# DLRM tower: raw weights in places of their own, ids issued earlier, and another place for the last rows in TensorE's order

**Profile.** How to read it: one execution, slowest core, us unless ns; L and a number is a source line. 1 busy time by engine, 2 the same in 40 slices (tenths; PEclk the granted TensorE clock), 3 DMA queues, 4 the chain that set the end, 5 groups by cost and what they waited for, 6 DMA issues and landing times.

```text
span 391.2 us, 14346 instructions
## 1 busy us (share of the span) xinstructions
PE 335.7 (86%) x6231; PEld 312.3 (80%) x6231; DVE 254.7 (65%) x758; ACT 186.0 (48%) x269; POOL 267.6 (68%) x279
## 2 busy tenths in 40 slices
PE   0777598875299999899999999999999999999976
PEld 0666597765287998799888998899889987999875
DVE  4478899705641949566783969396929593875241
ACT  2245662463313664256534663377337642665252
POOL 5777778777777777777777777777777777770000
PEclk9878699995879999999999999999999999999999
DMA  6978683367522657354643665266526662540000
GB/s 157 209 203 227 149 154 103 96 185 142 125 68 57 203 100 129 86 186 101 118 111 104 182 111 125 69 211 117 125 59 214 114 130 64 198 109 14 6 2 0
DMA packets 35559, 47.58 MB, mean 122 GB/s; under 512 B 16959, under 2 KB 27735, under 8 KB 35497
## 3 DMA queue, kind: packets, MB, share of 16 engines
q1 hardware_dynamic: 26249, 28.83, 25.0%
q0 software_dynamic: 8704, 17.84, 24.0%
q10 hardware_dynamic: 544, 0.00, 0.1%
HBM read 37.46 MB, written 9.18 MB: 119 GB/s over the span
## 4 chain that ended last, share of the span: by engine, by line
PE 47%; DMA 21%; DVE 19%; SPq 7%; issue 4%; ACT 2%; DVEq 0%
DVE onehot L645 16%; PE dot_ps L437 11%; PE turned L410 9%; PE turned L412 8%; PE h_ps L466 6%; DMA work<-in_tbl_dram 6%; DMA idsb<-in_ids_t_dram 5%; SPq L276 4%; PE h_ps L467 4%; DMA gram<-work 4%; PE h_ps L468 4%; DMA before_weights<-in_tbl_dram 4%; DMA work<-in_W_top_dram 3%; PE turned L422 2%; PE h_ps L509 2%
## 5 line engine op out<-in xcount | busy, mean ns | idle before, releaser
L391 POOL DMA_INDIRECT emb<-in_tbl_dram,ids_sb x272 | 266.9, 981 | 84.3 <-issue 80.8
L645 DVE TENSOR_SCALAR onehot<-idsb,rowid 125x256 fp32r<-125x256 int32 x656 | 202.9, 383 | 60.6 <-DMA idsb<-in_ids_t_dram 39.1
L410 PE MATMUL turned<-onehot,tab_hi 125*128 125x256 f32 x656 | 177.7, 306 | 26.8 <-DVE tab_lo L623 15.4
L412 PE MATMUL turned<-onehot,tab_lo 125*128 125x256 f32 x656 | 169.5, 292 | 0.0
L410 PEld LDWEIGHTS turned<-onehot,tab_hi 125*128 125x128 f32 x656 | 131.3, 200 | 31.6 <-issue 19.4
L412 PEld LDWEIGHTS turned<-onehot,tab_lo 125*128 125x128 f32 x656 | 131.7, 201 | 0.0
L552 ACT COPY emb_t<-turned 128x512 f32<-128x512 f32 x64 | 81.3, 1281 | 0.0
L544 ACT COPY emb_t<-turned 128x256 f32<-128x256 f32 x75 | 51.6, 688 | 58.8 <-PE turned L412 58.8
L437 PE MATMUL dot_ps<-emb_t 128*27 128x27 f32 x4096 | 57.4, 193 | 5.4 <-issue 4.3
L437 PEld LDWEIGHTS dot_ps<-emb_t 128*27 128x27 f32 x4096 | 47.4, 105 | 17.3 <-issue 6.5
L422 PE MATMUL turned<-ident,emb 128*128 128x128 f32 x272 | 42.2, 278 | 6.3 <-DMA emb<-in_tbl_dram,ids_sb 3.2
(11 more groups left out here) (51 smaller groups left out, 195.5 us busy)
## 6 DMA issues: line engine op xcount, KB each, us to landing
idsb<-in_ids_t_dram SPq DMA_DIRECT2D x80, 125.0 KB
gram<-work SPq DMA_DIRECT2D x7, 864.0 KB
emb<-in_tbl_dram,ids_sb POOLq DMA_INDIRECT x272
gram<-work SPq DMA_DIRECT2D x7, 416.0 KB
work<-in_tbl_dram SPq DMA_DIRECT2D x6, 448.0 KB
work<-gram SPq DMA_DIRECT2D x77, 27.0 KB
before_weights<-in_tbl_dram SPq DMA_DIRECT2D x3, 448.0 KB
before_weights<-in_tbl_dram SPq DMA_DIRECT2D x1, 560.0 KB
```

Of the source, the lines that this page charges most:

```text
L391: nc.gpsimd.indirect_dma_start(out=emb[:, tile, n, :], out_offset=None, in_=tables[f], in_offset=bass.IndirectOffsetOnAxis(ap=ids_sb[:, T ...
L410: nc.tensor.matmul(bank[:, 0:MACRO], tab_hi[0:RP, CHUNK0[n] + k, :], onehot[0:RP, c % RING, :], start=(k == 0), stop=False)
L412: nc.tensor.matmul(bank[:, 0:MACRO], tab_lo[0:RP, CHUNK0[n] + k, :], onehot[0:RP, c % RING, :], start=False, stop=(k == KTS[n] - 1)).then_ ...
L645: nc.vector.tensor_scalar(onehot[0:RP, c % RING, :], idsb[0:RP, u % NIDS, :], rowid[KTS[n]][0:RP, k:k + 1], None, ALU.is_equal).then_inc(o ...
```

**Starting point.**

- time, median of 3 (lowest, highest): 392.86 us (392.7, 395.24)
- profiled execution: time, span: 393.05 us, 391.2 us
- granted TensorE clock, mean: 0.956
- PE busy: 335.7 us (86%)
- GpSimd (POOL) busy: 267.6 us (68%), 272 gathers, mean 981 ns
- VectorE busy: 254.7 us (65%)
- ScalarE busy: 186.0 us (48%)
- HBM read, written: 37.46 MB, 9.18 MB

**Reference program.**

```python
# ids (2048, 27), 27 tables of 1000 to 125000 rows x 128, dense_ctx (2048, 16)
e = stack([tbl_f[ids[:, f]] for f in range(27)], axis=1)      # (2048, 27, 128)
dot = einsum('bnd,bmd->bnm', e, e)                            # 27 x 27 products of each sample
z = dot.reshape(2048, 729)[:, tri_indices]                    # the 351 pairs i < j
h = concatenate([z, dense_ctx], axis=1)                       # (2048, 367)
h = maximum(h @ W_top1 + b_top1, 0)                           # (2048, 512)
h = maximum(h @ W_top2 + b_top2, 0)                           # (2048, 256)
y = h @ W_top3                                                # (2048, 1)
```

**Patch.** The raw weight parts get places of their own: the first stays in `work`, the other four lie where the activations `h1_hi` and `h1_lo` come later (`stage` goes). All five loads are issued in a row after the tables, with the wait of the first alone. The broadcast ids up to 8 units past the last early unit of macro 1 are issued before SyncE's first `products`. In the last macro TensorE's order changes: the four batches of rows of the second tile come among the dots of its first tile and the dense layers of the macro before, and the dots of the second tile come last.

```diff
-    BODY = [("H", 0), ("D", 0, 0, 0), ("H", 1), "E", ("C",), ("D", 0, 0, 1), ("H", 2), "E", ("D", 0, 1, 0), ("H", 3), "E", ("D", 0, 1, 1),
-            ("D", 1, 0, 0), ("G", 0), "E", ("D", 1, 0, 1), ("G", 1), "E", ("D", 1, 1, 0), ("S",), ("D", 1, 1, 1),
-            "U", "R", "U", "R", "U", "R", "U", "R", "U", "R", "U", "U", "R", ("Z",), "U", "R", "U", "R", "U", "R"]
+    HEAD = [("H", 0), ("D", 0, 0, 0), ("H", 1), "E", ("C",), ("D", 0, 0, 1), ("H", 2), "E", ("D", 0, 1, 0), ("H", 3), "E", ("D", 0, 1, 1),
+            ("D", 1, 0, 0), ("G", 0), "E", ("D", 1, 0, 1), ("G", 1), "E", ("D", 1, 1, 0), ("S",), ("D", 1, 1, 1)]
+    MIDDLE = ["U", "R", "U", "R", "U", "R", "U", "R", "U", "R", "U", "U", "R", ("Z",), "U", "R", "U", "R", "U", "R"]
+
+    MIDDLE_LAST = ["U", "R", "U", "R", "U", "R", "U", "R", "U", "R", "U", "U", "U", ("Z",), "U", "U"]
+    HEAD_LAST = [("D", 0, 0, 0), ("R", 1, 0), ("H", 0), ("D", 0, 0, 1), ("H", 1), ("D", 0, 1, 0), ("R", 1, 1), ("H", 2), ("D", 0, 1, 1),
+                 ("H", 3), ("R", 1, 2), ("G", 0), ("G", 1), ("S",), ("R", 1, 3),
+                 ("D", 1, 0, 0), ("D", 1, 0, 1), ("D", 1, 1, 0), ("D", 1, 1, 1)]
...
-    for mm in range(NM + 1):
-        STEPS += steps_of([x for x in BODY if mm < NM or x[0] in "HGS"], mm)
-    at = STEPS.index(("Z", NM - 1))
-    STEPS[at:at + 1] = [("T", n) for n in range((NF + 3) // 4)] + [("P", c) for c in range(len(ZC))]
-    STEPS = [x for x in STEPS if x not in (("C", 0), ("C", NM - 1))]
+    for mm in range(NM - 1):
+        STEPS += steps_of(HEAD + (MIDDLE if mm < NM - 2 else MIDDLE_LAST), mm)
+    STEPS += steps_of(HEAD_LAST, NM - 1)
+    STEPS += [("T", n) for n in range((NF + 3) // 4)] + [("P", c) for c in range(len(ZC))]
+    STEPS += steps_of([x for x in HEAD if x[0] in "HGS"], NM)
+    STEPS = [x for x in STEPS if x != ("C", 0)]
...
+        with nc.sbuf_tensor("before_layers", [P, H1C * 2 * MACRO], fp32) as held:
+            raw_weights = [held[:, 2 * H2 * n:2 * H2 * (n + 1)] for n in range(H1C * MACRO // H2)]
         h1_hi = sb("h1_hi", [P, H1C, MACRO], f32r)
         h1_lo = sb("h1_lo", [P, H1C, MACRO], f32r)
...
-        stage = sb("stage", [P, 2, 2 * H2], fp32)
...
-        parts = [work[:, H2_AT:H2_AT + 2 * H2], stage[:, 0, :], stage[:, 1, :]]
+        parts = [work[:, H2_AT:H2_AT + 2 * H2]] + raw_weights
...
             def load_weights(n):
-
-                if n < 3:
+                if n == 0:
+
                     sp.wait_ge(lo_done, NO)
-                else:
-                    sp.wait_ge(w_lo_done, n - 2)
...
-            for n in range(3):
+            for n in range(NW):
                 load_weights(n)
+
+            ids_upto(UNIT[1, EARLY - 1] + NIDS)
             for m in range(NM - 1):
                 products(m)
                 pairs(m)
                 if m > 0:
                     send(m - 1)
                 for n in range(EARLY if m == 0 else 0, NO):
-                    if m == 0 and 3 <= n - EARLY + 2 < NW:
-                        load_weights(n - EARLY + 2)
 
                     ids_upto(UNIT[m + 1, n] + NIDS)
```

More of the change, by code:

```diff
@@ L171, in dlrm_tower @@
         gram = [nc.dram_tensor(f"gram{n}", [P, BB * G], fp32).ap() for n in range(2)]
-        parts = [work[:, H2_AT:H2_AT + 2 * H2], stage[:, 0, :], stage[:, 1, :]]
+        parts = [work[:, H2_AT:H2_AT + 2 * H2]] + raw_weights
         W_PARTS = [(parts[c][0:w, 0:H1], w1_hi[0:w, c, :], w1_lo[0:w, c, :], w_top1[c * P:c * P + w, :]) for c, (_, w) in enumerate(ZC)]
-        W_PARTS += [(parts[c // 2], w2_hi[:, c:c + 2, :].rearrange("p c h -> p (c h)"), w2_lo[:, c:c + 2, :].rearrange("p c h -> p (c h)"),
+        W_PARTS += [(parts[NZ + c // 2], w2_hi[:, c:c + 2, :].rearrange("p c h -> p (c h)"), w2_lo[:, c:c + 2, :].rearrange("p c h -> p (c h)"),
                      w_top2[c * P:(c + 2) * P, :].rearrange("(c p) h -> p c h", p=P)) for c in range(0, H1C, 2)]
```

**Outcome.** Run time went up by 1.7%.

The changed kernel took 400.99 us (median of 4 executions, 398.85 to 402.32) where the kernel before took 394.05 us (median of 4, 392.7 to 397.54): ratio 1.0167, 95% interval 1.0117 to 1.0217. The forecast was 389.6 us. The profiled execution took 398.85 us, with a span of 397.0 us (before: 393.05 and 391.2).

A forecast was written before the change was run, and what follows sets the result against it. TensorE, almost never idle from 110 us, and GpSimd's back-to-back gathers were taken as bounds. About 3 us surviving, up to 1 us from shorter landing, minus some tenths: 392.9 - 3.3 = 389.6 us, range 385.0 to 392.6.

The forecast's parts named there:

- I expect nearly all of these 15 us to go: TensorE between 75 and 110 us: waits of 7.2 us for ids and 7.8 us for weights' low halves nearly vanish.
- Only about 3 us survive: Macro 6's last rows: moved 15 us earlier, TensorE would meet the gathers and wait, keeping about 3 us.
- The 35 gathers counted from 310 us: From 310 us: 8 + 8 + 19 gathers against the last macro's 34, putting macro 6's last gather near 310 us.
- So this second bound goes, and the 3 us reach the end: Last macro: last gather 351.7, transposes 357.2 us would bind; half the dots and macro 6's layers go ahead, saving 3 us.
- minus some tenths for layers that now stand with fewer dots between them: Last macro: layers with fewer dots between them take some tenths of a us off the gain.
- the rival: Weight burst slows GpSimd's issue by 3 us, last macro's bunched layers cost 2 us: about 397 us; slower by over 1% 0.04.

**Why the prediction was wrong.**

The main cause: the new place of the last macro's second tile in TensorE's order makes the kernel slower, and the earlier loads give nothing back because the gathers hold TensorE. With the new order alone the kernel took 402.7 us where the kernel before took 395.4 (ratio 1.0176, 1.0063 to 1.0289), the same loss as the full change (1.0167, 1.0117 to 1.0217). With the new loads alone it took 394.4 us (ratio 1.0003, 0.9959 to 1.0048).

**"I expect nearly all of these 15 us to go": half right.** TensorE's waits for ids and weights between 75 and 110 us fell from 15.0 to 1.6 us. But 8.0 us of waits for gathered rows stood up in the same stretch, the longest 7.2 us, which the earlier stop had hidden. The first score came 7.3 us earlier, not 15.

**"Only about 3 us survive": nothing did.** The prediction set the landing of macro 6's last gather (near 310 us, with 2 us of work and landing 312) against the use of its rows "just after 315 us". The pace of the gathers held: the last of all starts at 351.7 us before and after. Three readings were off. The 35 gathers counted from 310 us hold one twice; 34 start behind macro 6's last one, which starts at 308.5 us before and 309.1 us after. TensorE turned those rows at 316.4 us, not at 315. And the way from the start of a gather to its use was not 2 us. The kernel after:

```profile
309.08 7.42 DMA emb<-in_tbl_dram,ids_sb
...
316.55 0.66 PE turned L428 x4
```

It is 7.4 us here, and 8.1 and 10.1 us at two other places of the same chain. This was the error that mattered. The Trainium skill, DMA: Bandwidth & Descriptors, section "Anatomy of one DMA — SWDGE (gpsimd) path", fits 2.0 us plus bytes / 436e3 for such a transfer, an estimate of 2.15 us for 64 KB; this trace does not agree, in stretches where the pairs and the broadcast ids use the DMA engines beside the gathers. In the kernel before, the semaphore updates in the trace show these rows landing until 316.35 us, and TensorE takes them up at 316.40 us. So it already stood where the gathers let it stand, though no wait is listed, and nothing could survive: the kernel after starts the same transposes at 316.55 us.

That the gathers hold it shows when some are left out. With the new loads alone seven waits for gathers took 8.2 us behind 110 us; with 4 of 34 gathers a macro left out as well there was none, and the kernel took 384.4 us. The kernel before with the same gathers left out took 390.5 us. So some 6 us are the loads' worth when gathers do not hold them, known roughly, since the two intervals touch (0.963 to 0.9805 and 0.9801 to 0.9968), and some 4.5 us come from the gathers alone.

**"So this second bound goes, and the 3 us reach the end": the step that failed,** together with the term beside it, "minus some tenths for layers that now stand with fewer dots between them". The last rows of the last macro were thought to be a bound that the new order would lift. With the new loads and the old order nothing bound there. TensorE's only wait between 317 and 360 us in that kernel is

```profile
PE h_ps L466 <- DVE h_lo L686: 0.5, 1, 0.5
```

and the small lead that it had at macro 6's last rows (0.9 us) was 1.9 us at the last rows of all. The transfers of the last gather end at 353.5 us there, and its rows are turned at 355.1 us. There was nothing to lift. The order's cost, put at some tenths (and in the rival at 2 us), was 7.3 us by the medians of the kernel with the order alone, and 5.8 us in the profiled span of the full change (its medians differ by 6.9 us, with no trace of the slower executions to say more). Of the 5.8 us, 0.4 arise ahead of the last macro's dots, and 5.4 behind their start:

1. The last rows are turned behind the last three layers. Their copy stands on ScalarE behind the copy of the score, and the dots of the second tile need it: TensorE is idle for 1.25 us.
2. The last layers have no dots between them: two waits for their own inputs, 0.50 and 0.56 us, which the kernel before does not have. This is the term of the prediction by name, and it alone is 1.1 us.
3. The 256 matmuls of the second tile's dots stand in one row. After 148 of them TensorE stops for 2.3 us. The kernel before has layers between most of the dots, and its longest stop there is 0.7 us, so that 1.7 us are new.
4. TensorE had been busy for 3.9 of 8 us when its granted clock fell to the lower of its two levels, 1.2 GHz, and the tail from the turned dots to the end took 19.1 us in place of 17.7.

Two other orders for the same end bear on these parts. With the last rows turned before the last layers, the wait for the copy is gone and the stop is 1.3 us: the kernel took 397.4 us (ratio 1.0047, 1.0006 to 1.0088). With layers laid between all dots the stop is gone, but a wait of 1.5 us for the copy stays and the clock falls as well: 396.7 us (1.0025, 0.999 to 1.0061). Both bring back most of the loss, and neither is faster than the old order. No run takes one part away and leaves the others as they are, so the shares are read from one trace.

**What the stop inside the dots is.** Its place and its timing point at the fetch of instructions. In the table, "began" and "ended" are those of the last transfer on queue 8 (the profile's instruction queue) before TensorE goes on:

| kernel | stop | transfer began, ended | TensorE went on | behind the transfer | matmuls from there to the end |
|---|---|---|---|---|---|
| before | 0.66 us | 363.62, 364.69 | 366.10 | 1.41 us | 339 |
| new loads alone | 0.70 us | 361.80, 362.87 | 364.27 | 1.40 us | 339 |
| after | 2.32 us | 373.09, 374.31 | 375.75 | 1.44 us | 211 |
| new order alone | 1.96 us | 376.15, 377.16 | 378.51 | 1.35 us | 211 |
| rows turned before the layers | 1.28 us | 377.98, 378.91 | 380.31 | 1.40 us | 211 |

TensorE goes on 1.35 to 1.44 us behind the end of a transfer in all five. Counting its records back from the end (weight loads, matmuls and its own waits), the stop stands 682 before the end in the first two kernels and 426 in the other three: exactly 256 apart. That the count of 148 dots recurs in three kernels is therefore one finding and not three, since all three have the same instructions behind it. The stops of 0.2 to 1.1 us that the traces of the kernels before and after put down to "issue" between 110 and 350 us, six and seven of them, also stand at multiples of 256 from there, 1.28 to 1.54 us behind the end of a transfer. The Trainium skill, Runtime: NRT & Kernel Launch, section "Instruction fetch mechanics", says that instructions come in blocks of 256, and that their fetch is hidden since instructions are dispatched more slowly than they arrive. The trace agrees with the first part (49 transfers and 0.80 MB, which is 16 KB each); by its second part there would be no stop. Each matmul of the dots is two records, a weight load and the matmul, so the 256 instructions ahead of the stop take 1.3 us; with the stop it was 3.6 us from one such place to the next (372.13 to 375.75 us). No run put other short instructions in their place, so the fetch is well supported and not isolated.

**The rival** was right about the side for half a reason: it gave about 397 us by slower gathers and bunched layers. The gathers were not slower (the last start is at 351.7 us in both); the bunched end did cost time, and more than the 2 us that it gave.

**What to carry to other kernels.**

Before pricing a wait that a change removes, find what the engine would meet next in the same stretch: here a queue of gathers, running at a fixed pace for the whole kernel, held TensorE at 317 us whatever was won before it. Time a producer by when its data is used or landed under load, not by when it is issued. Short matmuls are best laid among long ones: a row of 256 of them right behind the last copy that they need came with a wait and a stop here, and a lower clock behind it, even though the sum of the work is the same. A stop that the profile calls "issue" is worth holding against the instruction transfers and against a count of instructions.

**What the runs showed of the hardware.**

- A 64 KB gather took 7.4 to 10.1 us from its start on GpSimd to its use by TensorE at three places of one chain, while GpSimd went on issuing one every 1.25 us. The profile gives 4.8 us as the median from issue to landing over the kernel.
- Of 256 matmuls of the dots in a row (128x27, a weight load and a matmul each) 148 ran in 1.44 us and then TensorE stopped for 2.32 us, 1.96 us in a second kernel at the same count and 1.28 us in a third, also at 148. Two kernels with another order stopped exactly 256 instructions earlier, and TensorE went on 1.35 to 1.44 us behind the end of an instruction transfer in all five.
- The tail behind it cost 19.1 us with a stretch at the lower clock and 17.7 us without, with the same work. In the kernel with layers between all dots the clock fell as well (19.2 us from the turned dots to the end), although TensorE was busy for 6.3 of the 8 us before 380 us there. The kernel before was busy for 5.7 of the 8 us from 372 to 380 us and kept its clock. What sets the fall off is not shown.
- In three kernels with the same loads of ids and weights (the one before, the one with the new order alone, the one before with fewer gathers) TensorE's waits for them between 75 and 110 us were 15.0, 10.7 and 4.6 us in the profiled executions: a single trace gives such a term with a spread of its own size.
